# Unread TensorE products in three waits, and the row maxima moved to stack rows 96 to 98

**Profiler page.** The page is one execution under the profiler, slowest core; times in us unless marked ns, Lnnn a source line. Parts: engine busy times, 40 slices in busy tenths (PEclk is TensorE's granted clock), DMA queues, the critical chain, the costliest instruction groups (busy, mean ns, idle before and its releaser), DMA issues. The chain is left out here.

```text
span 836.3 us, 13402 instructions; the slowest of 8 cores (833.4 to 836.3 us)
## 1 busy us (share of the span) xinstructions
PE 792.9 (95%) x5282; PEld 561.4 (67%) x5282; DVE 503.0 (60%) x951; ACT 356.6 (43%) x604; POOL 166.2 (20%) x249
## 2 busy tenths in 40 slices
PE   3899999999999999999999897799999999999997
PEld 2688878898878888889889693122222222279997
DVE  5744564554554654664543557768888888376555
ACT  1731144611263512263422221267777777742121
POOL 2452020003020000010300001047888000200001
PEclk9999999999999999999999999599999999999999
DMA  7410000004010000010000011233443111200000
GB/s 192 132 52 27 1 30 23 1 2 9 2 63 20 1 1 2 13 45 1 29 2 1 1 46 55 75 117 89 134 144 92 28 40 26 54 1 1 1 1 26
DMA packets 20733, 32.98 MB, mean 39 GB/s; under 512 B 7633, under 2 KB 13993, under 8 KB 20417
## 3 DMA queue, kind: packets, MB, share of 16 engines
q0 software_dynamic: 4832, 16.46, 7.4%
q1 hardware_dynamic: 14399, 15.31, 6.6%
q10 hardware_dynamic: 1440, 0.36, 0.3%
HBM read 27.43 MB, written 4.57 MB: 38 GB/s over the span
## 5 line engine op out<-in xcount | busy, mean ns | idle before, releaser
L1459 DVE TENSOR_REDUCE tops<-raw 128x1 f32<-128x1024 f32 x128 | 151.8, 1219 | 35.2 <-PE raw L1566 35.1
L1543 ACT ACTIVATE pt<-shifted 128x512 f32<-128x512 f32 x242 | 133.0, 598 | 45.1 <-PE shifted L1596 44.0
L1566 PE MATMUL raw<-ks,qs 72*128 72x512 bf16 x256 | 94.2, 411 | 11.4 <-DVE tops L1459 4.8
L1596 PE MATMUL shifted<-qs,ks 96*128 96x512 bf16 x242 | 93.8, 394 | 0.6 <-ACT pt L1543 0.5
L1596 PEld LDWEIGHTS shifted<-qs,ks 96*128 96x128 bf16 x242 | 23.1, 98 | 94.5 <-ACT pt L1543 71.4
L971 PE MATMUL num_den<-vt,work 128*128 128x65 f32 x512 | 70.6, 262 | 0.0
L1607 PE MATMUL av<-pt,v_all 128*9 128x512 f32 x512 | 67.8, 602 | 0.1
L971 PEld LDWEIGHTS num_den<-vt,work 128*128 128x128 f32 x512 | 67.0, 191 | 0.2
L857 PE MATMUL upd<-wo,work 128*128 128x256 f32 x256 | 58.1, 380 | 0.8 <-ACT work L778 0.8
L857 PEld LDWEIGHTS upd<-wo,work 128*128 128x128 f32 x256 | 47.6, 190 | 8.3 <-issue 1.4
L901 PE MATMUL acc<-wv,feat_parts 128*128 128x512 f32 x192 | 52.5, 409 | 0.0
(11 more groups left out here) (243 smaller groups left out, 1376.8 us busy)
## 6 DMA issues: line engine op xcount, KB each, us to landing
w_in<-in_L_ffn_w POOLq DMA_DIRECT2D x16, 512.0 KB, 5.2
ks<-k_parts SPq DMA_DIRECT2D x12, 288.0 KB
x<-in_x POOLq DMA_DIRECT2D x4, 512.0 KB, 4.5
x<-in_L_attn_Wf POOLq DMA_DIRECT2D x4, 512.0 KB, 4.2
x_norm<-in_x POOLq DMA_DIRECT2D x3, 512.0 KB, 5.2
k_parts<-parts SPq DMA_DIRECT2D x12, 128.0 KB, 2.4
qs<-q_parts SPq DMA_DIRECT2D x15, 72.0 KB
kT<-in_L_attn_Wk SPq DMA_DIRECT2D x1, 1024.0 KB, 10.8
```

Source lines behind the costliest of these rows:

```text
L1459: v.tensor_reduce(tops[:, g % 2, tile, half:half + 1], S1[u % 2][:, :], axis=AX.X, op=ALU.max)\
L1543: s.activation(pt[:, r % (2 * PARTIALS), :], score_bank(r), ACT.Exp, scale=KPH ** -0.5).then_inc(exp_done, 1)
L1566: last = pe.matmul(S1[unit % 2][:, part * 512:(part + 1) * 512], qs[0:STACK, h % KEY_SETS, tile * P:(tile + 1) * P], ks[0:STACK, h % KEY_S ...
L1596: pe.matmul(score_bank(r), ks[0:ROWS, h % KEY_SETS, c * P:(c + 1) * P], qs[0:ROWS, h % KEY_SETS, :], start=True, stop=True).then_inc(shift ...
```

**Starting point.**

| | us |
|---|---|
| median of 3 runs | 839.01 (838.96 to 840.67) |
| the profiled execution's own time | 838.08 |
| its span, slowest core (core 2) | 836.3 |
| spans of the eight cores | 833.4 to 836.3 |
| PE busy in the span | 792.9 (95%) |
| DVE busy | 503.0 (60%) |
| ACT busy | 356.6 (43%) |
| mean granted TensorE clock of the cores | 0.978 to 0.983 |

**Reference program.**

```python
# attention part, for each batch (B = 2, T = 2048, D = 256; H = 16 heads)
x1 = x + linear_attention(layernorm(x), Wq, Wk, Wv, Wo)      # causal, DH = DV = 64
x1 = x1 + gelu(layernorm(x1) @ Wf1) @ Wf2
x  = layernorm(x + x1)
# softmax attention and experts (KPH = 8)
Q = (x @ q_w + q_b)[heads, 0:KPH];  K = x @ k_w + k_b;  V = x @ v_w + v_b
attn = softmax(Q @ K.T / sqrt(KPH));  ao = attn @ V
mla  = ao @ o_w[0:128] + o_b
probs = softmax(mla @ router_w + router_b)                   # top 2 of 8 experts, weights made to sum to 1
moe  = sum over e of combine[e] * (gelu(mla @ w1[e] + b1[e]) @ w2[e] + b2[e])
out  = layernorm(x + (x + 0.3 * moe))
```

**Modification.** It adds four unread float products ahead of the turn of the second norm in the last step, six after the last values of the first stage, one after every second raw product of the lead from the fourth on, and four bf16 ones ahead of the wait for the first maxima to be turned. The rows of the maxima move from 72 to 74 to rows 96 to 98 of the query stack; rows 72 to 95 and 99 to 127 of it are zero, and rows 72 to 127 of the key stack are minus one. Raw products now contract 96 rows instead of 72, shifted ones 128 instead of 96. The existing `keep_busy` calls are written with arguments, their products those of before, with 128 rows instead of 96 in the softmax stage.

```diff
--- before.py
+++ after.py
@@ -372,10 +372,10 @@
                 pool.wait_ge(rstd_ready[2], STEPS - 1)
                 pool.wait_ge(k_full, STEPS * PAIRS)
                 for h in range(KEY_SETS):
-                    pool.memset(ks[64:ROWS, h, :].bitcast(F32), TWO_MINUS_ONES).then_inc(hand.k_minus, 1)
+                    pool.memset(ks[64:P, h, :].bitcast(F32), TWO_MINUS_ONES).then_inc(hand.k_minus, 1)
                 pool.wait_ge(hand.k_minus, KEY_SETS)
                 pool.wait_ge(q_full, STEPS * PAIRS)
-                pool.memset(qs[64:ROWS, :, :].bitcast(F32), 0.0).then_inc(hand.q_clear, 1)
+                pool.memset(qs[64:P, :, :].bitcast(F32), 0.0).then_inc(hand.q_clear, 1)
                 pool.wait_ge(hand.q_clear, 1)
                 pool.memset(v_all[:, :, :, :], 1.0).then_inc(hand.v_set, 1)
                 pool.wait_ge(hand.v_set, 1)
@@ -1019,11 +1019,10 @@
                     last = pe.matmul(A[1][:, :], qw[:, c, :], feat_own[:, c, :], start=(c == 0), stop=False)
                 last.then_inc(own_early, 1)
 
-            def keep_busy(n):
-
-                pe.wait_ge(hidden_ready, STEPS * FC)
+            def keep_busy(n, moving, into):
+
                 for _ in range(n):
-                    pe.matmul(A[0][:, :], kw[:, 0, :], feat_own[:, 0, :], start=True, stop=True)
+                    pe.matmul(into[:, :], kw[:, 0, :], moving[:, 0, :], start=True, stop=True)
 
             def turn_last():
                 for t in range(NT):
@@ -1111,6 +1110,8 @@
                         pe.wait_ge(proj_taken, g)
                     for n in range(K_EARLY):
                         key_projection(g + 1, n)
+                if last:
+                    keep_busy(4, feat3, A[1])
                 for c in range(DC):
                     turn_norm(1, g, c, x3)
                 if last:
@@ -1175,11 +1176,13 @@
             for g in range(STEPS):
                 body(g, g == 0, g == STEPS - 1)
             own_queries_early()
-            keep_busy(3)
+            pe.wait_ge(hidden_ready, STEPS * FC)
+            keep_busy(3, feat_own, A[0])
             turn_last()
             own_queries()
             project(A[0][:, :], lambda c: kw[:, c, :], lambda c: feat3[:, c, :], proj_full)
             last_values()
+            keep_busy(6, feat3, U)
 
 
 TG = 1
@@ -1202,6 +1205,7 @@
 LAST = 32
 
 GROWTH = 6
+RAMP_FILL, TURN_FILL = 1, 4
 
 TAIL = H * KEY_TILES - LEAD - GROWTH + PARTIALS
 
@@ -1347,7 +1351,7 @@
             def load_shift(g):
 
                 sp.wait_ge(rows_ready, g + 1)
-                sp.dma_start(qs[STACK:STACK + PARTS, g % KEY_SETS, :].rearrange("r (q s) -> r q s", s=P),
+                sp.dma_start(qs[ROWS:ROWS + PARTS, g % KEY_SETS, :].rearrange("r (q s) -> r q s", s=P),
                              top_rows[:, g % 2, :]).then_inc(shift_ld[g % 2], 16)
 
             def store_output(h):
@@ -1547,6 +1551,11 @@
 
         @block.tensor
         def _(pe):
+            def keep_busy(n, rows, h):
+
+                for _ in range(n):
+                    pe.matmul(S2[1][:, :], ks[0:rows, h % KEY_SETS, 0:P], qs[0:rows, h % KEY_SETS, :], start=True, stop=True)
+
             def raw(k):
 
                 if k >= H * RAWS:
@@ -1563,12 +1572,14 @@
                     pe.wait_ge(hand.last_keys_ld, 16 * 2)
                 if part == 0 and unit >= 2:
                     pe.wait_ge(raw_taken, unit - 1)
-                last = pe.matmul(S1[unit % 2][:, part * 512:(part + 1) * 512], qs[0:STACK, h % KEY_SETS, tile * P:(tile + 1) * P],
-                                 ks[0:STACK, h % KEY_SETS, quarter * 512:(quarter + 1) * 512], start=True, stop=True)
+                last = pe.matmul(S1[unit % 2][:, part * 512:(part + 1) * 512], qs[0:ROWS, h % KEY_SETS, tile * P:(tile + 1) * P],
+                                 ks[0:ROWS, h % KEY_SETS, quarter * 512:(quarter + 1) * 512], start=True, stop=True)
                 if part:
                     last.then_inc(raw_full, 1)
 
             def turn_tops(g):
+                if g == 0:
+                    keep_busy(TURN_FILL, ROWS, 0)
                 pe.wait_ge(tops_ready, g + 1)
                 if g:
                     pe.wait_ge(rows_ready, g)
@@ -1593,7 +1604,7 @@
                     pe.wait_ge(raw_taken, H * UNITS)
                 elif r >= 2:
                     pe.wait_ge(exp_done, r - 1)
-                pe.matmul(score_bank(r), ks[0:ROWS, h % KEY_SETS, c * P:(c + 1) * P], qs[0:ROWS, h % KEY_SETS, :],
+                pe.matmul(score_bank(r), ks[:, h % KEY_SETS, c * P:(c + 1) * P], qs[:, h % KEY_SETS, :],
                           start=True, stop=True).then_inc(shifted_full, 1)
 
             def weigh(k):
@@ -1610,6 +1621,8 @@
 
             for k in range(LEAD):
                 raw_and_turn(k)
+                if k % 2 and k >= 3:
+                    keep_busy(RAMP_FILL, ROWS, 0)
             for k in range(H * QUADS):
 
                 at = k * PARTIALS
@@ -1645,23 +1658,17 @@
             pe.wait_ge(den_ready, 1)
             pe.wait_ge(rows_ready, GROUPS)
             pe.matmul(SPREAD, heads[:, :], den[:, 0, :], start=True, stop=True).then_inc(den_spread, 1)
-            def keep_busy(n):
-
-                pe.wait_ge(exp_done, H * KEY_TILES)
-                for _ in range(n):
-                    pe.matmul(S2[1][:, :], ks[0:ROWS, (H - 1) % KEY_SETS, 0:P], qs[0:ROWS, (H - 1) % KEY_SETS, :],
-                              start=True, stop=True)
-
             sum_last(0)
             weigh(H * QUADS - 1)
-            keep_busy(2)
+            pe.wait_ge(exp_done, H * KEY_TILES)
+            keep_busy(2, P, H - 1)
             sum_last(1)
-            keep_busy(4)
+            keep_busy(4, P, H - 1)
             pe.wait_ge(last_ready, LATE_HEADS)
             for t in range(NT):
                 last = pe.matmul(LAST_TURNED[:, t * P:(t + 1) * P], last_out[:, t, :], ec.ident[:, :], start=True, stop=True)
             last.then_inc(last_turned, 1)
-            keep_busy(4)
+            keep_busy(4, P, H - 1)
 
 
 def experts_stage(nc, scratch, ec, hand, w1, w2, out):
```

**Outcome.** The kernel needs nearly the same time, 0.44% less.

The changed kernel takes 836.57 us (median of 7 runs, 835.88 to 837.04) against 839.73 us of the kernel before beside it. The ratio is 0.9956, 95% interval 0.9946 to 0.9966: faster by 0.34 to 0.54%, and 836.5 us was forecast.

The account below looks back on a forecast made before the run. TensorE was taken to pace the kernel where the change acts, except in the lead, paced by DVE. Terms -3.7 - 0.4 + 1.0 + 1.0 - 0.4 gave -2.5 us: 836.5 us, between 832.8 and 841.0.

Parts of the forecast that it names:

- Where the price lay: Softmax stage: half clock costs little in the DVE-paced lead, much behind it, about 536 to 547 us.
- The size of that gain: Full clock behind the lead gains 3.7 us, bounded by six maxima, 7.3 us of DVE; earlier first maxima gain 0.4.
- The prices of the unread products: Six ahead of the softmax stage cost 1.0 us, four in the last step 1.0; kept clock there returns up to 1.
- More rows cost nothing by their columns: Raw and shifted products: contracting more rows adds no time; no gain was booked for them.
- rival: Softmax stage: clock stays half until weights times values, fillers' 2 us and some 0.8 unpaid: 841.8 us; slower had 0.18.
- the rival's other half: In the lead: the clock sinks all the same, as product, filler and DVE wait leave PE about half idle.

**Why the prediction hit the time and missed the cause.**

**The main cause.** The kernel became 3.2 us faster because TensorE's clock came back sooner at the start of the softmax stage, and it came back sooner because the products there contract more rows (raw ones 96 instead of 72, shifted ones 128 instead of 96). With the added rows alone, and none of the new unread products, the kernel took 835.36 us (ratio 0.9942, 0.9922 to 0.9963); with the unread products alone it took 842.62 us (1.0027, 1.0015 to 1.0039), slower than before. The whole change stands at 0.9956 (0.9946 to 0.9966). The traces, one execution each, show 3.5 us of the rows' gain between the first raw product and the experts (216.1 to 212.6 us, means of the cores); the interval of the ratio spans 3.1 to 6.6 us.

**The time was hit in part by luck.** The prediction gave the gain to the unread products. They had the rows beside them only because one change made both; with the unread products alone the forecast of 836.5 us would have missed 842.62 by 6.1 us. The forecast change was also -2.5 us from 839.01, and -3.2 from 839.73 was measured: the two absolute times agree better than the two changes.

**Where the price lay: right.** The prediction said that the half clock costs little in the lead (the 26 raw products ahead of the first shifted one), where DVE's maxima at 1.2 us a unit set the pace, and much behind it, where PE is full. From the first raw product to the experts' stage the mean of the cores fell from 216.1 to 211.2 us: 0.8 in the lead, 1.9 from the first shifted product to the first weighted values, 2.2 behind that, where the clock before was still at half for up to some 8 us more. The kernel before shows the same among its own cores: the three whose half clock lasted 34.1 us took 192.7 to 194.0 us from the first weighted values to the experts, the other five 190.4 to 191.3. With the lead's unread products taken out the clock was low for 13.7 to 17.1 us, mostly in the lead, and the lead took 16.1 instead of 15.9 us.

**The size of that gain: right behind the lead, too small in it.** On the core that the forecast was read from, 3.7 us were expected behind the lead, bounded by six maxima of DVE at 7.3 us (at the 1.19 us each that the prediction read they are 7.1, and its sum would be 3.9); 3.8 came (2.5 up to the first weighted values, 1.3 behind them), and 4.1 as the mean of all cores. For the lead 0.4 us were expected; that core's fell from 17.7 to 15.9 us and the mean from 16.7 to 15.9. That core, before, had stood 1.99 us for a transfer of keys in the lead, where it had no wait of that kind after:

```profile
524.52 1.89 PE L1566 MATMUL raw<-ks,qs 72*128 72x512 bf16 x4 [1.99 <-DMA ks<-k_parts]
```

How much of the lead's gain beyond the forecast is the later start of the products, and how much the transfers' own spread, was not separated.

**The prices of the unread products: right within half a microsecond.** Forecast were 1.0 us for the six ahead of the softmax stage and 1.0 for the four in the last step. Six float products took 5.32 us in a gap of 4.2, and all engines entered the next stage 1.1 us later on the mean, 1.4 on cores that had kept their clock in the last step. Four took 3.60 us in a gap of 2.46, and the turn came 0.8 us later. Two cores had lost the clock there for 3.4 us, at about 1 us each between the turn and the first raw product (42.8 and 43.0 us against 41.8), and do not any more: also as forecast.

**"More rows cost nothing by their columns": true, and the step that failed.** A shifted product takes 381 ns (median) over 96 rows and over 128. The prediction stopped there, booked the rows at nothing, and gave the whole gain to the unread products. It reasoned by busy time alone. But with the unread products kept and 72 rows in them and in the raw ones, PE was 97 to 100% busy for the 12.5 to 15.9 us up to the first shifted product and stayed at 1.2 GHz on all eight cores. With 96 rows, and the six unread products ahead of the stage left out, it was 89 to 100% busy and back at 2.4 GHz after 6.8 to 10.2 us, in the lead itself.
The Trainium skill, "TensorE: Matmul & The Clock Gate", Part 1, has the throttled clock as the default that activity releases, depending on how busy PE has been. By that rule the full lead of 72 rows should have released it. The runs here agree that idle time lets the clock fall (0.95 and then 0.50 behind a gap of 4.23 us) but not that busy time as the profile counts it is enough to raise it; the measurement decides.

**The trace before already held the sign.** There, on core 2, PE was busy in 4.90 and 4.96 of 5 us from 535 to 545 us, with products of 72 and 96 rows up to 543.77, at 0.50, and the clock returned at 546.8 us, about 3 us behind the first weighted values, which contract 128 rows:

```profile
540.00:545.00 5.00, 4.96 (x17) 0.83 (x15) 3.13 (x4) 2.68 (x5) 1.70 (x6) 0.50 0.00 0
543.77 1.90 PE L1607 MATMUL av<-pt,v_all 128*9 128x512 f32 x8
```

That was read only as a rival ("stays at half until the products of the weights times the values come"), with 841.8 us. Just that came about when the unread products ran without the added rows: 842.62 us. And the rival's other half was true of the change itself: the clock does sink in the lead on four of eight cores, for 3.4 to 6.8 us, but comes back in it or, on one core, 0.9 us behind it; with the rows of before and the same unread products it sank on all eight, for 23.9 to 30.7 us.

**What stays open.** Without the new unread products, 72 rows in the raw products and 128 in the shifted ones gave 0.9953 (0.9935 to 0.9971), and 96 with 99 gave 0.9955 (0.9937 to 0.9973), with the half clock down from 27.3 to 34.1 us to 20.5 to 23.9. In both the shifted products also reach past row 96; whether those few rows are enough with the rest as before was not run. What the chip sums up over the rows is not shown. The added rows of the query stack hold zeros, those of the key stack minus one, so rows count here although their products add nothing to the result. Whether two rows of zeros facing each other would count was not tried. Whether the new unread products are worth anything over the rows alone is not resolved: the means say 1.4 us gained in the softmax stage against 1.0 lost ahead of it and 0.8 in the last step, and the intervals of the ratios overlap.

**What to carry to other kernels.**

When PE is full and still at half clock, look at the shape of its products, not only at its busy time: here a contraction over few partitions was padded with rows that are zero on one side, at no time per product (381 ns either way). Do not count on unread products in waits by themselves: here they made the kernel slower alone (842.62 us), and their worth beside the rows is not resolved. If they are used, keep them shorter than the wait: six in a gap of 4.2 us moved every engine's next stage by 1.1 us. When a change has two parts for the same end, forecast each by itself; the part that seemed free was the one that worked.

**What the runs showed of the hardware that was not expected.**

- Granted clock and rows: PE at 5.00 of 5 us busy over 72 rows stayed at 0.50 (525 to 535 us, unread products kept and the rows of before); at 4.98 of 5 us over 96 rows (525 to 530 us, without the six unread products ahead of the stage) it went back to 1.00 in the same lead.
- Twin stretches of core 3, 5.00 and 5.00 of 5 us busy with 13 products each, differ in the rows (72 and 96 against 96 and 99, the maxima on rows 96 to 98); in the next 5 us one is at 0.50, the other at 1.00.
- In the lead, paced by DVE, half clock over 10.4 to 13.4 us made the lead 16.1 us long, against 15.9 as the mean with the unread products and 15.6 on the four cores that kept full clock: 0.1 to 0.5 us.
